# A decoder layer: preparing the feed-forward weights in the last attention passes instead of at the head

## What was changed

The feed-forward weights are no longer loaded in the head. They are loaded at the start of iteration 32 into the memory of `k_blk`, dequantised by VectorE in nine steps (three for each matrix) from unit 3 of iteration 32 to unit 3 of iteration 33, and transposed by TensorE in nine groups of four, one in each unit from unit 6 of iteration 32 to unit 6 of iteration 33. ScalarE writes the high part of each group, VectorE the low part. The rounding is now done by writing the quotient as a 16-bit integer instead of by adding and subtracting a constant. In the head ScalarE makes the high parts of the attention weights and biases, and VectorE clears the buffers that GpSimd cleared before. A semaphore increment in the LayerNorm statistics that nothing waited for is gone.

```diff
...
         with ExitStack() as c0:
             w_raw = sb("w_raw", [P, 8, NC, D], F32, c0)
             b_raw = sb("b_raw", [64, 8, D], F32, c0)
-            f_raw = sb("f_raw", [P, 3, 2 * FF], F32, c0)
-            f_amax = sb("f_amax", [P, 3, 48], F32, c0)
-            f_rec = sb("f_rec", [P, 3, 48], F32, c0)
             tmp_b = sb("tmp_b", [P, P], BF16, c0)
             block = c0.enter_context(nc.Block())
...
-                for n, w in enumerate((w_up, w_gate)):
-                    sp.dma_start(f_raw[:, n, :].rearrange("p (m k) -> p m k", m=NM),
-                                 w.rearrange("(m p) k -> p m k", p=P)).then_inc(s_wload, 16)
-                sp.dma_start(f_raw[:, 2, :].rearrange("p (r k) -> p r k", r=NC),
-                             w_down.rearrange("(r p) k -> p r k", p=P)).then_inc(s_wload, 16)
                 sp.dma_start(mask_c[:, :, :],
                              mask.rearrange("a b (t p) k -> p (a b t) k", p=P)).then_inc(s_wload, 16)
-            LOADED = 16 * (8 + 16 + 3 + 1)
+            LOADED = 16 * (8 + 16 + 1)
...
-                pool.memset(mask_b[0:64, 0, 0:WIN], NEG).then_inc(s_const, 1)
-                step(pool.memset(k_blk[:, :, :, :, :].rearrange("p a g h n -> p (a g h n)"), 0.0))
-                step(pool.memset(k2_blk[:, :, :, :, :].rearrange("p a g h n -> p (a g h n)"), 0.0))
-                for stack in (q_stack, q2_stack):
-                    step(pool.memset(stack[3 * QUAD:P, :, :, :].rearrange("p a g n -> p (a g n)"), 0.0))
+                step(pool.memset(mask_b[0:64, 0, 0:WIN], NEG))
...
+                dve.sem_inc(s_clear, 1)
+                step(dve.memset(k_blk[:, :, :, :, :].rearrange("p a g h n -> p (a g h n)"), 0.0))
+                step(dve.memset(k2_blk[:, :, :, :, :].rearrange("p a g h n -> p (a g h n)"), 0.0))
+                for stack in (q_stack, q2_stack):
+                    step(dve.memset(stack[3 * QUAD:P, :, :, :].rearrange("p a g n -> p (a g n)"), 0.0))
                 dve.wait_ge(s_wload, LOADED)
+                for k in range(8):
+                    dve.wait_ge(s_whi, k + 1)
+                    step(dve.scalar_tensor_tensor(out=w16[:, k, :, 1, :], in0=w_raw[:, k, :, :], scalar=WS,
+                                                  in1=w16[:, k, :, 0, :], op0=ALU.mult, op1=ALU.subtract))
+                lo = slice(32, 33)
+                dve.wait_ge(s_bhi, 2)
+                step(dve.scalar_tensor_tensor(out=bias16[lo, :, :], in0=b_raw[lo, :, :], scalar=WS,
+                                              in1=bias16[lo, :, :], op0=ALU.mult, op1=ALU.subtract))
                 step(dve.tensor_scalar(mask_c[:, :, :], mask_c[:, :, :], MASK_SCALE, None, ALU.mult))
+            @block.scalar
+            def _(act):
+                act.wait_ge(s_wload, LOADED)
+                for k in range(8):
+                    act.activation(w16[:, k, :, 0, :], w_raw[:, k, :, :], ACT.Copy, scale=WS).then_inc(s_whi, 1)
+                act.wait_ge(s_clear, 1)
                 for hl in range(2):
                     row = slice(32 * hl, 32 * hl + 1)
-                    step(dve.tensor_scalar(bias16[row, :, :], b_raw[row, :, :], WS, None, ALU.mult))
-                lo = slice(32, 33)
-                step(dve.scalar_tensor_tensor(out=bias16[lo, :, :], in0=b_raw[lo, :, :], scalar=WS,
-                                              in1=bias16[lo, :, :], op0=ALU.mult, op1=ALU.subtract))
-                for k in range(8):
-                    step(dve.tensor_scalar(w16[:, k, :, 0, :], w_raw[:, k, :, :], WS, None, ALU.mult))
-                    step(dve.scalar_tensor_tensor(out=w16[:, k, :, 1, :], in0=w_raw[:, k, :, :], scalar=WS,
-                                                  in1=w16[:, k, :, 0, :], op0=ALU.mult, op1=ALU.subtract))
-                blocks = f_raw[:, :, :].rearrange("p a (n k) -> p (a n) k", k=QBLOCK)
-                amax = f_amax[:, :, :].rearrange("p a n -> p (a n)")
-                rec = f_rec[:, :, :].rearrange("p a n -> p (a n)")
-                wide = [P, 3 * 48, QBLOCK]
-                step(dve.tensor_reduce(out=amax, in_=blocks, axis=AX.X, op=ALU.max, apply_absolute_value=True))
-                step(dve.tensor_scalar(amax, amax, 1.0 / 7.0, TINY, ALU.mult, ALU.max))
-                step(dve.reciprocal(rec, amax))
-                step(dve.tensor_tensor(blocks, blocks, rec.unsqueeze(2).to_broadcast(wide), ALU.mult))
-                step(dve.tensor_scalar(f_raw[:, :, :], f_raw[:, :, :], MAGIC, MAGIC, ALU.add, ALU.subtract))
-                dve.tensor_tensor(blocks, blocks, amax.unsqueeze(2).to_broadcast(wide), ALU.mult).then_inc(s_wq, 1)
...
+                    act.activation(bias16[row, :, :], b_raw[row, :, :], ACT.Copy, scale=WS).then_inc(s_bhi, 1)
         a = att
...
+        f_raw = k_blk[:, :, :, :, :].rearrange("p a g h n -> p (a g h n)").bitcast(F32)[:, 0:3 * 2 * FF]\
+            .rearrange("p (a k) -> p a k", a=3)
+        f_scale = q_stack[:, :, :, :].rearrange("p a g n -> p (a g n)").bitcast(F32)
+        f_amax = f_scale[:, 0:3 * 48].rearrange("p (a n) -> p a n", a=3)
+        f_rec = f_scale[:, 3 * 48:6 * 48].rearrange("p (a n) -> p a n", a=3)
+        MATRICES = (1, 0, 2)
+        f_q16 = f_scale[:, 6 * 48:6 * 48 + FF].bitcast(I16)
+        WSTEPS = 5
+        f_bank = (A.s_bank, A.t_bank)
+        def late(it, k):
+            return (it.i - BATCH) * UNITS + k
+        def matrix_step(it, k):
+            n = late(it, k) - 3
+            return (MATRICES[n // 3], n // 3, n % 3) if 0 <= n < 9 else None
+        def quad(it, k):
+            n = late(it, k) - 6
+            return n if 0 <= n < 9 else None
         with nc.Block() as block:
             @block.sync
             def _(sp):
+                def load_ffn_weights():
+                    sp.wait_ge(A.s_scores, unit(BATCH - 1, UNITS - 1))
+                    for a in MATRICES:
+                        w = (w_up, w_gate, w_down)[a]
+                        m = NC if a == 2 else NM
+                        sp.dma_start(f_raw[:, a, :].rearrange("p (m k) -> p m k", m=m),
+                                     w.rearrange("(m p) k -> p m k", p=P)).then_inc(s_fload, 16)
...
                 def body(it):
+                    if it.i == BATCH:
+                        load_ffn_weights()
...
+                def transpose_weights(q):
+                    pe.wait_ge(s_wq, WSTEPS * (q // 3 + 1))
+                    if q == 0:
+                        pe.wait_ge(A.s_u, unit(BATCH - 1, UNITS - 1))
+                        pe.wait_ge(A.s_hi, unit(BATCH - 1, UNITS - 1))
+                        pe.wait_ge(A.s_p32, unit(BATCH - 1, UNITS - 1))
+                    if q >= 2:
+                        pe.wait_ge(s_we, q - 1)
+                    for j in range(4):
+                        if q < 6:
+                            a, m, c = MATRICES[q // 3], 2 * (q % 3) + j % 2, j // 2
+                            src = f_raw[:, a, m * D + c * P:m * D + (c + 1) * P]
+                        else:
+                            m, r = 2 * (q - 6) + j // 2, j % 2
+                            src = f_raw[:, 2, r * FF + m * P:r * FF + (m + 1) * P]
+                        last = pe.transpose(f_bank[q % 2][:, j * P:(j + 1) * P], src, ident[:, :])
+                    last.then_inc(s_wt, 1)
...
+                        if quad(it, k) is not None:
+                            transpose_weights(quad(it, k))
                 pe.wait_ge(s_init, 1)
                 pipeline(pe, body)
+            def weight_part(q, hl):
+                if q < 6:
+                    cols = slice(MATRICES[q // 3] * FF + 2 * (q % 3) * P, MATRICES[q // 3] * FF + 2 * (q % 3 + 1) * P)
+                    return w_gu_t[:, :, hl, cols]
+                return w_down_t[:, 2 * (q - 6):2 * (q - 6) + 2, hl, :]
+            def weight_bank(q):
+                return f_bank[q % 2][:, :].rearrange("p (c k) -> p c k", c=2)
             @block.scalar
             def _(act):
+                def weight_high(q):
+                    act.wait_ge(s_wt, q + 1)
+                    act.activation(weight_part(q, 0), weight_bank(q), ACT.Copy, scale=WS).then_inc(s_wh, 1)
...
                         exps(A, it, k)
                         exps(C, it, k)
+                        if quad(it, k) is not None:
+                            weight_high(quad(it, k))
...
+                def weight_step(a, nth, part):
+                    done = WSTEPS * nth
+                    blocks = f_raw[:, a, :].rearrange("p (n k) -> p n k", k=QBLOCK)
+                    q16 = f_q16[:, :].rearrange("p (n k) -> p n k", k=QBLOCK)
+                    amax, rec = f_amax[:, a, :], f_rec[:, a, :]
+                    wide_ = [P, 48, QBLOCK]
+                    if part == 0:
+                        dve.wait_ge(s_fload, 16 * 3)
+                        dve.tensor_reduce(out=amax, in_=blocks, axis=AX.X, op=ALU.max,
+                                          apply_absolute_value=True).then_inc(s_wq, 1)
```

(29 more changed lines are left out.)

## The computation

```python
def lpbq_dequant(w):
    wb = w.reshape(O, I // 32, 32)
    s = jnp.maximum(jnp.max(jnp.abs(wb), axis=-1, keepdims=True) / 7.0, 1e-12)
    return (jnp.clip(jnp.round(wb / s), -8.0, 7.0) * s).reshape(O, I)

x = x + self_attention(layernorm(x))          # 16 heads of 16, window of 64
x = x + cross_attention(layernorm(x), ctx)    # 120 context rows, additive mask
x = x + ffn(layernorm(x))
# ffn: up = qdq(h @ dq(w_up).T); gate = qdq(h @ dq(w_gate).T);
#      o = qdq(qdq(gate * sig(gate)) * up); o @ dq(w_down).T
# w_up, w_gate: 768 x 256; w_down: 256 x 768
```

## Baseline

| | before |
|---|---|
| time, median of 3 runs (range) | 1808.75 us (1808.65 to 1810.84) |
| profiled execution, its own time | 1816.29 us |
| span of the profile | 1814.5 us |
| VectorE busy | 1608.6 us (89%) |
| TensorE busy | 1581.8 us (87%) |
| ScalarE busy | 1193.6 us (66%) |
| GpSimd busy | 917.3 us (51%) |
| mean granted TensorE clock | 0.957 |

### Its profile

One profiled execution on the slowest core, in us unless ns is written; L12 is line 12 of the kernel. 1 busy time (PEld: TensorE's weight loads), 2 busy tenths in 40 slices (PEclk: granted clock), 3 DMA queues, 4 the chain that ended last, 5 costly groups with the idle time before them and its releaser, 6 DMA issues. The chain is left out here.

```text
span 1814.5 us, 51869 instructions
## 1 busy us (share of the span) xinstructions
PE 1581.8 (87%) x20148; PEld 1225.3 (68%) x20148; DVE 1608.6 (89%) x2767; ACT 1193.6 (66%) x2041; POOL 917.3 (51%) x892
## 2 busy tenths in 40 slices
PE   0179999999999999999999999987699999885999
PEld 0157888888888888878888888875244444332888
DVE  5758999999999999999999999985499899899887
ACT  0046777777778777777777777765466699743332
POOL 5025887787778778777777877776000000000000
PEclk9889999999999999999999999987699999998999
DMA  3034444344344434434343443421337746662565
GB/s 101 12 97 114 126 121 116 115 124 124 109 126 122 125 110 129 124 109 131 110 130 109 133 120 111 128 65 56 121 135 295 282 153 239 226 224 77 169 231 179
DMA packets 226025, 246.20 MB, mean 136 GB/s; under 512 B 51696, under 2 KB 184064, under 8 KB 225792
## 3 DMA queue, kind: packets, MB, share of 16 engines
q1 hardware_dynamic: 225792, 243.02, 42.5%
HBM read 137.11 MB, written 99.35 MB: 130 GB/s over the span
## 5 line engine op out<-in xcount | busy, mean ns | idle before, releaser
L1013 POOL TENSOR_TENSOR self_p_lo<-self_p,self_p_hi 128x512 f16<-128x512 f32 x256 | 297.0, 1160 | 112.8 <-ACT self_p L739 112.6
L999 POOL TENSOR_TENSOR cross_u<-cross_y,cross_mx 128x480 f32<-128x480 f32 x256 | 252.7, 987 | 137.4 <-DVE cross_mx L866 136.1
L1013 POOL TENSOR_TENSOR cross_p_lo<-cross_p,cross_p_hi 120x512 f16<-120x512 f32 x256 | 297.2, 1161 | 7.1 <-ACT cross_p L739 7.0
L1138 PE MATMUL banks<-x_hl,w_gu_t 128*128 128x512 f16 x528 | 202.9, 384 | 27.4 <-DVE x_hl L1394 11.1
L737 ACT ACTIVATE self_p_hi<-banks 128x512 f16<-128x512 f32 x256 | 152.8, 597 | 84.7 <-PE banks L607 84.5
L1139 PE MATMUL banks<-x_hl,w_gu_t 128*128 128x512 f16 x528 | 202.5, 383 | 0.0
L1140 PE MATMUL banks<-x_hl,w_gu_t 128*128 128x512 f16 x528 | 202.3, 383 | 0.0
L1067 POOL PARTITION_ALL_REDUCE stats<-stats x5 | 1.8, 350 | 389.7 <-DVE stats L1060 389.7
L737 ACT ACTIVATE cross_p_hi<-banks,shift 120x512 f16<-120x512 f32 x256 | 179.3, 700 | 17.2 <-PE banks L607 16.7
L852 DVE SCALAR_TENSOR_TENSOR self_u<-banks,self_mx 128x512 f32<-128x512 f32 x256 | 177.0, 692 | 8.8
L847 DVE TENSOR_REDUCE self_mx<-banks 128x4 f32<-128x512 f32 x256 | 174.5, 682 | 10.4 <-PE banks L573 9.8
(11 more groups left out here) (219 smaller groups left out, 5165.3 us busy)
## 6 DMA issues: line engine op xcount, KB each, us to landing
q_stack<-q_scratch SPq DMA_DIRECT2D x192, 128.0 KB, 2.8
q_scratch<-q_t SPq DMA_DIRECT2D x64, 256.0 KB, 2.7
x_scratch<-x SPq DMA_DIRECT2D x64, 256.0 KB, 2.1
x_hl<-x_parts_scratch SPq DMA_DIRECT2D x28, 512.0 KB, 5.0
k_blk<-k_scratch SPq DMA_DIRECT2D x192, 64.0 KB, 2.7
raw_gate_scratch<-stage SPq DMA_DIRECT2D x16, 768.0 KB, 3.3
slot_in<-raw_gate_scratch SPq DMA_DIRECT2D x16, 768.0 KB, 4.3
up_scratch<-f_up SPq DMA_DIRECT2D x12, 768.0 KB, 4.1
```

The source lines that it names most:

```text
L999: pool.tensor_tensor(C.u[:, r, :].rearrange("p (h n) -> p h n", h=HU), C.y[:, r, :].rearrange("p (h n) -> p h n", h=HU), C.mx[:, r, :].uns ...
L1013: pool.tensor_tensor(att_.p_lo[0:n, kk % 4, :], att_.p32[0:n, kk % 2, :], att_.p_hi[0:n, kk % 4, :], ALU.subtract).then_inc(att_.s_lo, 1)
L1138: pe.matmul(bank, w_gu_t[:, k, 0, cols], hi, start=k == 0, stop=False)
```

## Expected

The prediction took one VectorE chain to bound the kernel before the first LayerNorm; 1808.75 us less 51 us at the head plus 18 us in the last passes gave 1776 us, range 1764 to 1790 us.

## Timing with the edit

Run time went down by 3.0%.

| | before | after |
|---|---|---|
| time, median of 4 runs | 1809.80 us | 1755.57 us (1755.12 to 1756.72) |
| ratio, 95% interval | | 0.9696 (0.9682 to 0.9709) |
| span of the profile | 1814.5 us | 1753.3 us |
| mean granted TensorE clock | 0.957 | 0.965 |
| first x load issued | 78.29 us | 23.84 us |

The account below looks back on a forecast made before the run.

Parts of the forecast that it names:

- the sum: Whole kernel: 1808.75 us less 51 us at the head plus 18 us in the last passes, near 1776 us.
- The head: Before the first LayerNorm: first x load at 27 us, a gain of about 51 us; 44 us if clears run half as fast.
- the wait for the loads: At the head: loads land near 13 us, and VectorE's moved clears, about 10 us, finish within that wait.
- GpSimd's clears bounded nothing: At the head: GpSimd loses its clears, which bounded nothing; no gain was counted for this.
- The late cost: Last passes: 18 us charged for VectorE's returning work, about 8 in the first late pass and 10 in the second.
- VectorE's passes: Last passes: three matrices of about 5.4 us on VectorE, a third of each full pass.
- the third that was stated: Last passes: VectorE busy 13.74 and 12.96 of 20 us, so over a third idle, much of it chain waiting.
- The loads cost VectorE 0.4 us of waiting: Last passes: the weight load is issued early enough that its wait should be short; no size given.
- The strongest way to a slower end: Nine late units become serial rounds, some 6 us more each, 54 us; head gains only 44; near 1819 us; slower: chance 0.03.

## Afterwards

### Why the prediction was right or wrong

The direction was right, the time 20 us too high. The main cause of the measured 54.2 us is the head: the first x load is issued at 23.84 us in place of 78.29, because VectorE no longer dequantises and splits the feed-forward weights before attention starts, and because ScalarE and VectorE share the constants. Putting the weights' preparation back into the head of the changed kernel cost 26.9 us, and making the constants the old way 21.7 us. Of the head's gain the late stretch takes 14.8 us back, and the full iterations add what the prediction left out.

- **The step that failed: the sum.** It was written as the head's gain and the late cost alone (1808.75 - 51 + 18), with nothing for the full iterations. But the diff also removed a semaphore increment that stood alone on VectorE, three times an iteration, and there VectorE is busy 33.6 of 34.80 us. Putting this increment back into the changed kernel took it from 1755.57 to 1774.02 us, 18.5 us; leaving it out of the kernel before brought 16.2 us. Without this part the change would have come out at 1774 us, beside the 1776 us forecast; that nearness is partly luck, since the head gained 3.5 us more than forecast and the late passes cost 3.2 us less.
- **Why so much.** The increment delays the next VectorE instruction by 0.11 us, 0.33 us an iteration (35.13 against 34.80 us), about 10 us. It also lengthens, in every full iteration, TensorE's wait for the shift behind the statistics of x1 from 1.20 to 1.42 us. In six of 26 iterations of a profile TensorE's granted clock then fell to near half (0.63 and 0.52 in two stretches of 2 us), and the iteration took 36.27 us: 1.14 us more, 6.8 us for the six. No kernel without the increment showed such an iteration. Why these six and not the others stays open.
- **The head: mechanism right, size a little low.** A gain of 51 us was forecast, with the first x load at 27 us; it was 54.45 us. The loads landed at 12.20 us (13 forecast), and the clears took 9.5 us (10 forecast) but, unlike the forecast, they did not finish in the wait for the loads: they ended at 14.90 us. ScalarE's high parts and bias rows covered most of the overrun: from the landing of the loads to the end of the constants it was 11.14 us, against 10.69 us with the weights put back at the head, where the loads land after the clears.
- **A premise that was wrong: that GpSimd's clears bounded nothing.** With the constants made as before and the weights still late, the first x load came at 41.14 us and the kernel took 1777.3 us: VectorE's one-input operations stood behind the clears (6.51 us for an operation of 0.43 us). The forecast did not suffer, as it counted the new head directly. The Trainium skill ("SBUF — State Buffer", section "Who interferes with whom") says that VectorE in a two-port mode and GpSimd take turns on a shared pair of ports, each blocking the other for a whole instruction; the trace agrees, 6.51 us against 0.43 us, and a GpSimd memset of 0.14 us that began under such an operation took 1.10 us.
- **The late cost: 18 us charged, 14.8 us measured** (16.2 us against the changed kernel with the weights at the head). It was split as 8 us for the first late iteration and 10 us for the second; they lasted 3.8 and 11.2 us longer. VectorE's passes were underestimated (16 us by a third of each full pass; 20.6 us in the trace), but the first iteration hid more of them (VectorE had idled 13.3 of the 40 us read there, a little under the third that was stated). The largest part of the difference is the last product, 2.60 us in place of 1.65 for each matrix: all three began while GpSimd worked on cross-attention, and ended 1.6 us after the GpSimd instruction that was running. In the head GpSimd had been idle beside the passes, so a price read there was too low here. The loads cost VectorE 0.4 us of waiting, as forecast.
- **The strongest way to a slower end did not come about.** Nine serial rounds of TensorE, ScalarE and VectorE would have cost 54 us. With the passes left out the transposes, high and low parts cost 2.9 us, and in the second late iteration of the changed kernel VectorE waited 1.7 us for them: in four of the nine groups ScalarE's copy had ended 0.4 to 2.9 us before VectorE's low part began.

Undone one at a time, the parts read: the increment 18.5 us, the constants 21.7 us, the move 26.9 us. They do not add up to 54.2 us, mainly since the constants are worth less with the weights at the head. Of the two kernels that have the weights there and no increment, the one with the shared constants issued the first x load 14.7 us earlier (64.33 against 78.98 us), and the ratios (0.9854 and 0.9910) put its gain at about 10 us, give or take some 7 us by their intervals; with the weights late it was 17.3 us in the head and 21.7 us in all. The traces show why: with the old constants the clears ended at 34.9 us with the weights late and at 35.1 us with them at the head, though the loads landed at 12.5 and 19.2 us, so with the earlier loads VectorE stood behind the clears for longer (28.1 against 25.3 us from the loads to the end of the constants). Of the 21.7 us, 1.28 us are the load of ScalarE's function table, which moves from the path of the first norm to the start of the head, and 1.4 us lie in iteration 31, where one profile's clock fell and the other's did not.

### What to carry to other kernels

Preparation that is first read late can be put where the engine that does it idles, but count that engine's work there: 24.6 us of added VectorE work cost 14.8 us, as one of the two iterations ran full. Read a diff for what it takes out of the longest loop, down to an instruction that is not counted as busy: on the engine that sets the pace, 0.1 us three times an iteration, with what it did to TensorE's clock, was a third of this result. Look at both engines in a handover: here each fall of TensorE's clock in a full iteration followed the wait that VectorE's delay had lengthened. And read the price of an operation where the engines beside it work as they will in its new place.

### What the runs showed of the hardware

- A semaphore increment issued as an instruction of its own, behind a wait for the engine's own results, cost VectorE 0.11 us each time (0.89 against 0.78 us from statistics to aggregate). The Trainium skill ("VectorE: DVE Perf Modes", section "The DRAIN you can't avoid") says of a chain of copies that a semaphore after each one costs nothing extra; the 0.11 us here are of an increment that no operation carries.
- TensorE's clock fell to near half (0.63 and 0.52 in two stretches of 2 us) just after a wait of 1.42 us. In the two kernels with this wait in every full iteration the clock fell in 6 of 26 of them, each time 1.4 to 1.9 us after the wait; in the five kernels where the wait is 1.19 to 1.21 us it fell in no full iteration. The wait does not decide it alone: the next iteration had 1.43 us too and kept its clock.
- VectorE cleared `k_blk` in 4.33 us as 5,120 words, GpSimd in 8.62 us as 10,240 halves. The Trainium skill ("VectorE: DVE Perf Modes", section "Zero memsets can be issued as uint32 (trn2)") says that a clear takes one cycle an element whatever its type; the trace agrees for VectorE, 0.91 us for 1,024 words, 4.33 us for 5,120, and 0.94 us for 1,056 halves of `v`.
- VectorE's product with both inputs in SBUF and GpSimd's subtraction did not overlap: the product begun at 1171.03 us ended 1.61 us after GpSimd's subtraction, and two subtractions that began under VectorE's products took 2.67 us in place of 1.16.
